# Graph attention on one core: x and the result in long runs, a reordered prologue, and a last batch with a buffer of its own

**Profiler page.** The page is one execution under the profiler, slowest core; times in us unless marked ns, Lnnn a source line. Parts: engine busy times, 40 slices in busy tenths (PEclk is TensorE's granted clock), DMA queues, the critical chain, the costliest instruction groups (busy, mean ns, idle before and its releaser), DMA issues.

```text
span 169.8 us, 3364 instructions
## 1 busy us (share of the span) xinstructions
PE 154.5 (91%) x1329; PEld 152.4 (90%) x1329; DVE 141.0 (83%) x255; ACT 109.1 (64%) x161; POOL 65.0 (38%) x59
## 2 busy tenths in 40 slices
PE   5965996999999999999999999999999999999820
PEld 5865996999999999999999999999999999898820
DVE  0746689799998999899989998999989448995880
ACT  3183998856974698486876588459749875040560
POOL 2530421404345263608171625435454026134351
PEclk9997899999999999999999999999999999999995
DMA  5999999999993999089935996399604000400421
GB/s 141 335 420 428 369 409 387 404 421 365 413 425 140 321 423 415 41 241 423 419 156 145 388 426 284 88 321 426 282 6 118 4 0 2 124 6 0 139 66 54
DMA packets 21972, 42.33 MB, mean 249 GB/s; under 512 B 1089, under 2 KB 17729, under 8 KB 17985
## 3 DMA queue, kind: packets, MB, share of 16 engines
q1 hardware_dynamic: 21520, 41.95, 66.4%
q10 hardware_dynamic: 432, 0.13, 0.4%
HBM read 37.88 MB, written 4.19 MB: 248 GB/s over the span
## 4 chain that ended last, share of the span: by engine, by line
PE 67%; DVE 14%; DMA 10%; SPq 3%; POOL 2%; issue 2%; POOLq 0%; DVEq 0%
PE acc L635 53%; DMA xs<-in_x 10%; DVE weights L455 7%; PE prep L612 6%; PE g_row L630 4%; PE prep L601 3%; SPq L182 1%; POOL res L251 1%; DVE y L531 1%; DVE num L527 1%; DVE ey L537 1%; DVE rden L529 1%; DVE stats L419 1%; DVE num L464 1%; PE prep L616 1%
## 5 line engine op out<-in xcount | busy, mean ns | idle before, releaser
L635 PE MATMUL acc<-v,weights 128*128 128x129 f32 x1024 | 119.1, 275 | 1.4 <-DVE num L527 1.0
L635 PEld LDWEIGHTS acc<-v,weights 128*128 128x128 f32 x1024 | 116.8, 192 | 1.8 <-DVE num L527 1.2
L455 DVE SCALAR_TENSOR_TENSOR weights<-g_row,q_col,edges 128x1024 f32<-128x1024 f32 x64 | 79.2, 1275 | 6.4 <-PE g_row L630 6.4
L327 ACT ACTIVATE edges<-adj_cols 128x2048 bf16<-128x2048 int32 x31 | 58.8, 1908 | 24.5 <-DVE weights L455 24.5
L239 POOL TENSOR_TENSOR v<-wh,b_col 128x1032 f32<-128x1032 f32 (+2 forms) x9 | 15.5, 1723 | 36.4 <-ACT b_col L321 36.4
L429 DVE TENSOR_SCALAR xn<-xs,stats,rstd 128x128 f32<-128x128 f32 x64 | 24.3, 442 | 2.5 <-POOL rstd L234 2.5
L251 POOL TENSOR_TENSOR res<-ey,xs 128x1024 f32<-128x1024 f32 x7 | 16.5, 2360 | 12.8 <-DVE ey L474 12.8
L231 POOL TENSOR_SCALAR var<-stats 128x8 f32<-128x8 f32 (+1 forms) x9 | 1.8, 202 | 38.5 <-DVE stats L419 38.5
L419 DVE BATCH_NORM_STATS2 stats<-xs 128x6 f32<-128x256 f32 x32 | 11.3, 416 | 6.0 <-DMA xs<-in_x 6.0
L245 POOL TENSOR_TENSOR y<-num,rden 128x1024 f32<-128x1024 f32 x7 | 13.3, 1898 | 7.0 <-DVE rden L470 7.0
L612 PE MATMUL prep<-u,hT 128*128 128x130 f32 x128 | 15.8, 276 | 0.1
(11 more groups left out here) (46 smaller groups left out, 72.2 us busy)
## 6 DMA issues: line engine op xcount, KB each, us to landing
adj_cols<-in_adj_turned SPq DMA_DIRECT2D x31, 1024.0 KB, 11.4
xs<-in_x SPq DMA_DIRECT2D x7, 512.0 KB, 7.2
out<-res SPq DMA_DIRECT2D x7, 512.0 KB, 3.6
adj_cols<-in_adj_turned SPq DMA_DIRECT2D x2, 512.0 KB, 7.1
xs<-in_x SPq DMA_DIRECT2D x2, 256.0 KB, 3.8
out<-xn SPq DMA_DIRECT2D x8, 64.0 KB, 1.7
w_rows<-in_w ACTq DMA_DIRECT2D x1, 64.0 KB, 2.6
u<-in_w_turned ACTq DMA_DIRECT2D x1, 64.0 KB, 6.1
```

The source lines that it names most:

```text
L327: nc.scalar.activation(edges[:, 2 * c:2 * c + 2], adj_cols[:, slot], ACT.Relu, scale=LARGE).then_inc(edges_ready, 1)
L455: nc.vector.scalar_tensor_tensor(weights[:, jt], g_row[:, :], q_col[:, n % 2, jt:jt + 1], edges[:, jt], ALU.max, ALU.min).then_inc(weighte ...
L635: return nc.tensor.matmul(bank_of(i), weights[:, jt, i * P:(i + 1) * P], v[:, n % 2, jt], start=jt == 0 and i % 3 == 0, stop=jt == TILES - ...
```

**Starting point.**

| what | value |
|---|---|
| time of the profiled execution / its span | 171.6 us / 169.8 us |
| PE busy, share of the span | 154.5 us (91%) |
| DVE | 141.0 us (83%) |
| ACT | 109.1 us (64%) |
| POOL | 65.0 us (38%) |
| chain that ended last, by engine | PE 67%; DVE 14%; DMA 10% |
| mean transfer rate by slices of 4.25 us, slices 1 to 13 | 141 335 420 428 369 409 387 404 421 365 413 425 140 GB/s |
| transfers of x of 512 KB, from issue to landing | 7.2 us (median of 7) |
| load of `w_turned`, from issue to landing | 6.1 us |

**Computes.**

```python
h = jnp.maximum(_layernorm(x, axis=-1), 0.0)      # x: (8, 1024, 128)
Wh = jnp.einsum('bni,oi->bno', h, W)
si, sj = Wh @ a1, Wh @ a2                          # a1, a2: the halves of a
e = jax.nn.leaky_relu(si[:, :, None] + sj[:, None, :], negative_slope=0.2)
attention = jax.nn.softmax(jnp.where(adj > 0, e, -9e15), axis=-1)   # adj: int32
out = x + jax.nn.elu(jnp.einsum('bij,bjo->bio', attention, Wh))
```

**Change tried.**

- `x` and the result lie in memory as (batch, 128 partitions, 8 tiles, 128) instead of (batch, 1024, 128). A partition's 8 tiles of x are then one run of 4096 bytes instead of 8 runs of 512 bytes. The host reorders the arrays.
- The sum of squares is no longer divided by D. VectorE adds D times epsilon, GpSimd keeps the power alone, and the missing factor sqrt(D) goes into the scale of ScalarE's Relu.
- ScalarE runs its first activation before it issues the loads of `w`, `a` and `w_turned`, and drains the first half of batch 0 before the first mask. The drain of the column sum is a function of its own, which the factors no longer wait for.
- VectorE normalises batch 0 before it copies `u`, and takes the score maxima of batch 0 between the halves of batch 1.
- TensorE computes `fill_m(0)` and `fill_g(0)` right after the projection of batch 0. The transposes and the projection of batch 1 go into the loop of batch 0, as for all later batches.
- The last batch writes its exponentials into `hT`, and VectorE no longer waits for the residual of the batch before.

```diff
-            sp.dma_start(tiles(xs[:, 0, 0:HN]), x_t[0, :, 0:HT]).then_inc(x_head_loaded, 16)
+            sp.dma_start(tiles(xs[:, 0, 0:HN]), x[0, :, 0:HT]).then_inc(x_head_loaded, 16)
...
-                nc.gpsimd.tensor_scalar(var[:, t0:t1], stats[:, n % 2, t0:t1, 2], 1.0 / D, EPS, ALU.mult, ALU.add
-                                        ).then_inc(var_ready, 1)
...
+            def scaled_variance(n, t0, t1, count):
+                dve.wait_ge(stats_ready, count)
+                nc.vector.tensor_scalar(var[:, t0:t1], stats[:, n % 2, t0:t1, 2], D * EPS, None, ALU.add
+                                        ).then_inc(var_ready, 1)
...
+            act.wait_ge(consts_ready, CONSTANTS)
+            nc.scalar.activation(rden[:, :], neg_half[:, :], ACT.Exp).then_inc(warmed, 1)
             nc.scalar.dma_start(w_rows[:, :], w).then_inc(w_loaded, 16)
...
-            act.wait_ge(consts_ready, CONSTANTS)
-            nc.scalar.activation(rden[:, :], neg_half[:, :], ACT.Exp).then_inc(warmed, 1)
+            drain_hT(0, 0)
             act.wait_ge(adj_head_loaded, 16)
             nc.scalar.activation(edges[:, 0], adj_cols[:, 0, 0], ACT.Relu, scale=LARGE).then_inc(head_marked, 1)
-            prepare(0)
-            for i in range(len(WH_FILLS)):
-                drain_wh(0, i)
+            drain_hT(0, 1)
+            drain_wh(0, 0)
+            widen_hsum(0)
+            drain_wh(0, 1)
+            drain_wh(0, 2)
             exp_factors(0)
-            prepare(1)
+            drain_sum(0)
             exp_shifted(0)
...
+            prepare(1)
             mark_edges(0, 1)
...
-            fill_hT(1, 0)
-            fill_hT(1, 1)
             fill_m(0)
             fill_g(0)
-            for i in range(len(WH_FILLS)):
-                fill_wh(1, i)
             for n in range(LAST):
-                if n > 0:
-                    fill_hT(n + 1, 0)
-                    fill_hT(n + 1, 1)
+                fill_hT(n + 1, 0)
+                fill_hT(n + 1, 1)
                 sum_source(n, 0)
                 sum_source(n, 1)
-                if n > 0:
-                    for i in range(len(WH_FILLS)):
-                        fill_wh(n + 1, i)
+                for i in range(len(WH_FILLS)):
+                    fill_wh(n + 1, i)
...
             dve.wait_ge(y_ready, LAST)
-            dve.wait_ge(res_ready, LAST)
```

More of the change, by code:

```diff
@@ L1 @@
+import math
 import concourse.bass as bass
@@ L13, in graph_attention_kernel @@
 def graph_attention_kernel(nc, x, adj, adj_turned, w, w_turned, a, out):
-    BATCHES, N, D = x.shape
-    P = 128
-    TILES = N // P
+    BATCHES, P, TILES, D = x.shape
+    N = TILES * P
     HT = TILES // 2
@@ L29, in graph_attention_kernel @@
     NO_EDGE = -9e15
+    ROOT_D = math.sqrt(D)
     WH_FILLS = ((0, 3), (3, 6), (6, 8))
@@ L38, in graph_attention_kernel @@
     LAST_ORDER = (0, 3, 6, 1, 4, 7, 2, 5)
-    x_t = x.rearrange("b (t p) d -> b p t d", p=P)
-    out_t = out.rearrange("b (t p) d -> b p t d", p=P)
     adj_t = adj.rearrange("b (t p) j -> b p t j", p=P)
@@ L101, in graph_attention_kernel @@
         prep_filled, drained, hsum_ready = sem("prep_filled"), sem("drained"), sem("hsum_ready")
-        m_filled = sem("m_filled")
+        m_filled, wh_ready = sem("m_filled"), sem("wh_ready")
         sjmax_ready, m_ready = sem("sjmax_ready"), sem("m_ready")
@@ L139, in graph_attention_kernel @@
         gen_rows = wh[:, 0]
-        last = xn
+        last, last_e = xn, hT
         CHAIN = 5
@@ L176, in load_x @@
             def load_x(n):
-                sp.dma_start(tiles(xs[:, n]), x_t[n]).then_inc(x_loaded[n], 16)
+                sp.dma_start(tiles(xs[:, n]), x[n]).then_inc(x_loaded[n], 16)
             def load_adj(n, c):
@@ L185, in store @@
                 sp.wait_ge(res_ready, n + 1)
-                sp.dma_start(out_t[n], tiles(res[:, :])).then_inc(stored, 16)
-            sp.dma_start(tiles(xs[:, 0, 0:HN]), x_t[0, :, 0:HT]).then_inc(x_head_loaded, 16)
-            sp.dma_start(tiles(xs[:, 0, HN:N]), x_t[0, :, HT:TILES]).then_inc(x_loaded[0], 16)
+                sp.dma_start(out[n], tiles(res[:, :])).then_inc(stored, 16)
+            sp.dma_start(tiles(xs[:, 0, 0:HN]), x[0, :, 0:HT]).then_inc(x_head_loaded, 16)
+            sp.dma_start(tiles(xs[:, 0, HN:N]), x[0, :, HT:TILES]).then_inc(x_loaded[0], 16)
             sp.dma_start(adj_cols[:, 0, 0:1], adj_turned[0, :, 0:1]).then_inc(adj_head_loaded, 16)
@@ L209, in _ @@
                 sp.wait_ge(last_res, k + 1)
-                sp.dma_start(out_t[LAST, :, i], last[:, cols]).then_inc(last_stored[i], 16)
+                sp.dma_start(out[LAST, :, i], last[:, cols]).then_inc(last_stored[i], 16)
             def general_tile(n, r, t):
@@ L215, in general_tile @@
                 sp.wait_ge(gen_res_ready, r + 1)
-                sp.dma_start(out_t[bass.ds(n, 1), :, t:t + 1, :].rearrange("o p t d -> p (o t d)"), gen_res
+                sp.dma_start(out[bass.ds(n, 1), :, t:t + 1, :].rearrange("o p t d -> p (o t d)"), gen_res
                              ).then_inc(gen_stored, 16)
@@ L228, in _, with reciprocal_deviation @@
         def _(pool):
-            def reciprocal_deviation(n, t0, t1, count):
-                pool.wait_ge(stats_ready, count)
-                nc.gpsimd.tensor_scalar(var[:, t0:t1], stats[:, n % 2, t0:t1, 2], 1.0 / D, EPS, ALU.mult, ALU.add
-                                        ).then_inc(var_ready, 1)
+            def reciprocal_deviation(t0, t1, count):
                 pool.wait_ge(var_ready, count)
@@ L261, in _ @@
             pool.wait_ge(consts_ready, CONSTANTS)
-            reciprocal_deviation(0, 0, HT, 1)
-            reciprocal_deviation(0, HT, TILES, 2)
-            reciprocal_deviation(1, 0, TILES, 3)
+            reciprocal_deviation(0, HT, 1)
+            reciprocal_deviation(HT, TILES, 2)
+            reciprocal_deviation(0, TILES, 3)
             scale_rows(0, 0, 2)
@@ L268, in _ @@
                 if n + 2 < BATCHES:
-                    reciprocal_deviation(n + 2, 0, TILES, n + 4)
+                    reciprocal_deviation(0, TILES, n + 4)
                 if n > 0:
@@ L278, in _ @@
                 pool.wait_ge(last_elu, k + 1)
-                nc.gpsimd.tensor_tensor(last[:, cols], ey[:, cols], x_of(LAST, i, i + 1), ALU.add).then_inc(last_res, 1)
+                nc.gpsimd.tensor_tensor(last[:, cols], last_e[:, cols], x_of(LAST, i, i + 1), ALU.add).then_inc(last_res, 1)
             def general_batch(n):
@@ L290, in drain_hT @@
                 act.wait_ge(prep_filled, FILLS * n + half + 1)
-                nc.scalar.activation(hT[:, half * HN:(half + 1) * HN], prep[half][:, :], ACT.Relu,
+                nc.scalar.activation(hT[:, half * HN:(half + 1) * HN], prep[half][:, :], ACT.Relu, scale=ROOT_D,
                                      accum_out=hsum[:, half:half + 1]).then_inc(drained, 1)
@@ L306, in drain_wh, with drain_sum @@
                 done = nc.scalar.activation(wh[:, n % 2, t0:t1, 0:UW], src, ACT.Copy)
[L307 to L311, removed]
+                done.then_inc(drained if t1 < TILES else wh_ready, 1)
+            def drain_sum(n):
+                t0, t1 = WH_FILLS[-1]
+                o = (t1 - t0) * UW + 2
+                wait(act, num_copied, len(BANKS) * (n - 1))
+                nc.scalar.activation(tiny_row[:, n % 2, 0:D], prep[(1 + len(WH_FILLS)) % 3][:, o:o + D], ACT.Copy, scale=TINY
+                                     ).then_inc(drained, 1)
             def exp_factors(n):
-                act.wait_ge(drained, DRAINS * (n + 1))
+                act.wait_ge(wh_ready, n + 1)
                 nc.scalar.activation(g_col[:, :], wh[:, n % 2, :, 0], ACT.Exp, scale=FACTOR)
@@ L359, in _ @@
                 drain_wh(1, i)
+            drain_sum(1)
             for c in range(2, CHUNKS):
@@ L370, in _ @@
                             drain_wh(n + 1, i)
+                        drain_sum(n + 1)
                     exp_factors(n + 1)
@@ L380, in _ @@
                 act.wait_ge(last_y, k + 1)
-                nc.scalar.activation(ey[:, cols], y[:, cols], ACT.Relu, scale=-1.0).then_inc(last_neg, 1)
+                nc.scalar.activation(last_e[:, cols], y[:, cols], ACT.Relu, scale=-1.0).then_inc(last_neg, 1)
                 act.wait_ge(last_neg, k + 1)
-                nc.scalar.activation(ey[:, cols], ey[:, cols], ACT.Exp, scale=-1.0).then_inc(last_ey, 1)
+                nc.scalar.activation(last_e[:, cols], last_e[:, cols], ACT.Exp, scale=-1.0).then_inc(last_ey, 1)
             def general_batch(n):
@@ L387, in general_batch @@
                     act.wait_ge(gen_hT_filled, 2 * n + half + 1)
-                    nc.scalar.activation(hT[:, half * HN:(half + 1) * HN], prep[half][:, :], ACT.Relu).then_inc(gen_hT, 1)
+                    nc.scalar.activation(hT[:, half * HN:(half + 1) * HN], prep[half][:, :], ACT.Relu,
+                                         scale=ROOT_D).then_inc(gen_hT, 1)
                 for i, (t0, t1) in enumerate(WH_FILLS):
@@ L425, in row_statistics @@
```

(25 more changed lines are left out.)

**Predicted.** With TensorE full in the middle, the prediction took the start of its solid stretch and what follows it to count. 170.7 us less 2.0 at the end and 1.4 in the prologue gave 167.3 us, 8 times in 10 between 166.0 and 168.9.

**Effect.** Slower: a run takes 2.0% more time than it did.

The changed kernel takes 174.5 us (median of 4 runs, 173.63 to 176.24) against 170.72 us for the kernel before (170.17 to 171.63): a ratio of 1.0199, 95% interval 1.0129 to 1.0269. It is slower. The ratio leaves out the longest run after (176.24 us), which is slow against its fellows and is the one that was profiled (span 174.5 us; the other three 171.8 to 172.9 us), so the trace after shows more loss than the median has.

What follows compares the result with a forecast made beforehand.

Steps and rivals of the forecast that it cites:

- The step that failed: Prologue: small loads issued some 1.5 us later behind ScalarE's table load, so the first transposes may slip by a microsecond.
- The strongest way to a slower time: Prologue: late `a` and `w_turned`, with a fallen clock, delay the solid stretch by 3 us: 171.7 us; slower given 0.03.
- x of batch 2 sooner by 1.7 us: Prologue: 0.56 us lost per x load, so with three loads in long runs it lands sooner; 1.4 us counted.
- the prediction's 2 to 3 us: Prologue: attention weights of batch 0 start that much sooner, with `g_row` computed ahead of batch 1's transposes.
- The projection of batch 1 inside batch 0: Prologue: ScalarE marks the second chunk only after batch 1 is prepared; no size of its own.
- The last batch: End: VectorE's 2.13 us idle behind the residual of batch 6 goes; a gain of 2.0 us.
- The middle: Middle: TensorE busy for all of 20.00 us, so nothing shows unless VectorE's extra addition eats its 0.75 us of slack.

**Why the prediction was wrong.**

The forecast was 167.3 us (166.0 to 168.9), 3.4 us less than before; the measured time is 174.5 us, 3.8 us more.

**The main cause.** TensorE stood still behind the load of `a`. The change issues that load 0.5 us later, with ScalarE's first activation ahead of it, and at the same time lengthens the runs in which the transfers of x beside it move. In the trace after, `a` (1 KB) lands at 9.15 us, 7.48 us after its issue; before, it took 3.3 us. In TensorE's program the product with `a` and a round of warming matmuls stand ahead of the transposes of batch 0, so these start at 12.40 us instead of 7.74, and the solid stretch of TensorE, from which it is busy nearly without a gap, begins at 32.34 us instead of 28.81. With the small loads (`w`, `a`, `w_turned`) alone issued first again, the kernel took 171.49 us, 3.0 us less than as changed; with the loads left late and the product moved behind the transposes, it took 172.21 us, 2.3 us less. Two different cures of the same wait give back most of the 3.8 us, so this is shown.

**The step that failed.** The prediction saw the late issue, put it at some 1.5 us, and wrote that the first transposes "may slip by a microsecond". The issue was only 0.5 us later (1.67 us against 1.18), but the transposes slipped by 4.66 us. What it left out is that the time from issue to landing could grow: the microsecond is about what 1.5 us of delay gives if that time stays at 3.3 us. The time of `a` from issue to landing in the four combinations:

| | small loads first | small loads behind the activation |
|---|---|---|
| x in runs of 512 bytes | 3.5 us, kernel 172.09 us | 5.3 us, kernel 173.61 us |
| x in long runs | 4.2 us, kernel 171.49 us | 7.5 us, kernel 174.5 us |

Each is one trace; two more kernels with long runs agree (4.4 us with the small loads first and the projection moved back, 6.9 us with them late and the product moved).

The strongest way to a slower time that the prediction named (a late `a`, and a clock fallen behind longer gaps, 171.7 us) is what came; a slower outcome was given 0.03. Its 3 us for the later start were close to the 3.53 measured, but it credited the end with 2.0 us, of which 0.8 was there, and had nothing for the 1.57 us that the fallen clock took behind that start in the trace after.

**x of batch 2 sooner by 1.7 us.** This term, 1.4 us of it in the sum, was not there either, so curing the wait for `a` does not give the forecast: with the small loads first and the projection back in the prologue, the kernel took 170.62 us, as long as before (170.65 us beside it). The sum took a lower transfer rate for each of three loads of x; ahead of 22.6 us the page before has one such slice (369 GB/s, the fifth), and its slow first two, 141 and 335 GB/s, were as slow with long runs (139 and 339 with the small loads first). In the traces in which VectorE waited for x of batch 2, it could start on it at 22.06, 22.12 and 22.38 us with long runs, and at 22.65, 21.70 and 22.27 us with runs of 512 bytes. The rate did rise, from 390 GB/s before to 424 after between 15 and 20 us, but by 20 us only some 0.14 MB more had moved (6.88 to 6.94 MB in the three traces with long runs, 6.74 to 6.80 in the others), by an estimate 0.3 us at these rates, less than the landing varies. Since VectorE needs it in the middle of batch 0, the attention weights that started 2.7 us sooner (15.59 us with the small loads first, as the prediction's 2 to 3 us had it) only led to a longer wait for it or for the masks.

**The projection of batch 1 inside batch 0** got one clause and no price of its own, that ScalarE marks the second chunk of the mask later. With the small loads first, putting it back in the prologue gave 170.62 us instead of 171.49, in different sets of runs (0.03 us below and 0.70 us above the kernel before beside them): it cost 0.7 to 0.9 us.

**The last batch.** VectorE would no longer wait for the residual of batch 6, and 2.0 us were forecast for that. The wait did go, the size was wrong: the kernel before with this part alone took 169.98 us against 170.79, a gain of 0.8 us (ratio 0.9963, 0.9925 to 1.0000). VectorE did start its tiles 2 us sooner, but its first division took 1.68 us instead of 0.29, until GpSimd's addition of the residual was over. The semaphore that went had hidden a second wait, for the end of the same addition. The trace before shows such a wait in the middle of the kernel, where no semaphore asks for it (the lines stand in the last section).

**The middle** was read rightly: TensorE 20.00 of 20 us busy before and after; VectorE's extra addition of 0.17 us in each batch changes nothing there.

What stays open: with the small loads first and the projection in the prologue, the kernel takes 170.62 us, and the kernel before with the last batch's part alone 169.98 us. They stood in different sets, and their ratios to the kernel before (0.9970 and 0.9963) do not differ by their intervals, so the runs do not show whether the rest of the prologue's change costs or gives anything.

**What to carry to other kernels.**

A small load on whose landing an in-order engine stands is to be issued before the bulk, and its time from issue to landing is not a constant that moves with the instruction: it grows with what is queued beside it. Where it can't be early, nothing that doesn't need it should stand behind it in the program of the engine that waits. And before a wait is priced at its length, look at what the engine that it waited for is doing: if the two engines can't work at once on such operations, the wait comes back as a longer instruction.

**What the runs showed of the hardware.**

**Small loads beside large ones.** The profile counts 432 packets on the queue that carries `w`, `a` and `w_turned`. Of these (q10; packets, MB, share of 16 engines), the first 5 us of the kernel before moved

```profile
q10 hardware_dynamic: 415, 0.12, 12.1%
```

and those of the kernel after

```profile
q10 hardware_dynamic: 159, 0.07, 4.9%
```

while the queue of the large transfers moved 1092 packets with 0.69 MB before and 354 with 0.79 MB after. With the issue unchanged, the long runs alone do it: with the loads late, q10 moved 273 packets in these 5 us beside short runs and 159 beside long ones; with the loads early, 422 and 299. That fits engines that take turns between the two queues: fewer and larger packets on one leave fewer turns to the other. The Trainium skill, "DMA: Bandwidth & Descriptors", section "Queues, rings and completion order", states that each DMA engine goes round between the queues at the granularity of packets, where a packet is a bundle of several descriptors, so not surely what the profile counts. The four landing times agree in direction (longer runs of x, with the issue unchanged, add 0.7 and 2.2 us), and no run here takes the rule apart from other causes.

**VectorE's division waits for GpSimd's addition.** While GpSimd added two SBUF tensors (2.35 us), VectorE's sum from PSUM and its reciprocal of one column kept their 0.29 and 0.16 us, and the division of 128 columns from SBUF took 1.67 us, to the end of the addition. The Trainium skill, "SBUF — State Buffer", section "SBUF: two separate sides", describes a port pair that VectorE, in some of its operations, shares with GpSimd under an exclusive lock for a whole instruction; the trace agrees, with the division ending 0.09 us behind GpSimd. The trace before had the same in the middle: a normalisation of one tile by VectorE (`xn`, the same kind of operation on the same size), started while GpSimd divided a batch, took 1.68 us and ended 0.08 us behind GpSimd; the last line gives the shortest, the median and the longest of all 64 in ns.

```profile
60.38 1.90 POOL L245 TENSOR_TENSOR y<-num,rden 128x1024 f32<-128x1024 f32 x1
60.68 1.68 DVE L429 TENSOR_SCALAR xn<-xs,stats,rstd 128x128 f32<-128x128 f32 x1
...
L429 DVE TENSOR_SCALAR xn<-xs,stats,rstd x64: 331/336/1685, 6.6 to 119.7; 128x128 f32<-128x128 f32 x64
```

Not every operation of GpSimd does this: in the trace after, eight `xn` took 2.36 us from 5.94 us on, although GpSimd computed a power of 128 x 4 from 6.12 to 7.16 us.

**The clock.** At the start of the solid stretch the granted clock fell to 0.50, the 1.2 GHz level, in the traces of the changed kernel, of the one with x in short runs and of the one with the product moved, and 32 products took 5.21, 5.22 and 5.22 us; with the small loads first it stayed at 1.00, and they took 3.57. TensorE had been idle just before for 2.35, 2.35 and 1.88 us where the clock fell and for 1.84 us where it stayed; the last two lie so close together that no run here says what decides. In the profiled execution of the kernel before, the clock was at 0.50 from 15 to 18 us, after an idle us from 13 to 14, and by the chain of waits that cost nothing: the start of the solid stretch hung on x of batch 2.
